# Moving the first expert's folds, merges and high parts behind the last routing in a fused attention and mixture-of-experts kernel

### What does this kernel compute?

```python
h = layernorm(x) * (1 + ca) + sa                  # x: 8 batches x 512 tokens x 256
x = x + ga * attention(h)                         # 16 heads, relative bias, causal
h = layernorm(x) * (1 + cb) + sb
scores = softmax(h @ Wg.T)                        # 8 experts
expert_weights, expert_indices = top_k(scores, 2)
expert_weights = expert_weights / expert_weights.sum(-1)
gates = (one_hot(expert_indices, 8) * expert_weights[..., None]).sum(axis=1)
h1 = h @ W1[e].T + (h @ A1[e].T) @ B1[e].T + b1[e]      # each W is 256 x 512, rank of A, B is 16
h3 = h @ W3[e].T + (h @ A3[e].T) @ B3[e].T + b3[e]
g = silu(h1) * h3
y_e = g @ W2[e].T + (g @ A2[e].T) @ B2[e].T + b2[e]
x = x + gb * sum_e gates[e] * y_e
```

### What was edited?

The folds, merges and high parts of the first expert are taken out of the "end" steps and put at the start of the expert stage, behind the routing of the last batch in the queues of TensorE, ScalarE and VectorE. In SyncE's queue the loads of the second expert's weights and low parts, and of the biases, are moved from step 4 to step 10 of "end", behind the store of `x1` at step 9; `low_clear` says that GpSimd has cleared a low part's buffer.

```diff
--- before.py
+++ after.py
@@ -512,12 +512,16 @@
                 elif kind == "end" and i == 4:
 
                     sp.wait_ge(pv_done, 4 * B)
-                    for e in range(2):
-                        for j in range(6):
-                            load_weights(sp, w_all, k, e, j)
-                    for e in range(2):
-                        sp.wait_ge(k.low_clear, e + 1)
-                        load_low(sp, low_d, k, e)
+                    for j in range(6):
+                        load_weights(sp, w_all, k, 0, j)
+                    sp.wait_ge(k.low_clear, 1)
+                    load_low(sp, low_d, k, 0)
+                elif kind == "end" and i == 10:
+
+                    for j in range(6):
+                        load_weights(sp, w_all, k, 1, j)
+                    sp.wait_ge(k.low_clear, 2)
+                    load_low(sp, low_d, k, 1)
                     sp.dma_start(k.b13[:], b13_all).then_inc(k.biases_in, 16)
                     sp.dma_start(k.b2_rows[:], b2.rearrange("e c -> (e c)").partition_broadcast(P).rearrange(
                         "p (e c) -> p e c", e=E)).then_inc(k.biases_in, 16)
@@ -729,10 +733,6 @@
                     values(kind, *part)
                 for name in step_tasks(kind, i, [AUX_END]):
                     task(kind, b, name)
-                if kind == "end" and i == 8:
-
-                    for j in range(6):
-                        fold(pe, k, 0, j)
 
         each_batch(pe, body)
 
@@ -823,9 +823,6 @@
         def body(kind, b):
             for i in range(STEPS):
                 turned, part = transposed_head(kind, b, i), values_part(kind, b, i - 1)
-                if kind == "end" and i == 14:
-                    for j in range(6):
-                        split_high(act, nc.scalar, k, 0, j)
                 if kind != "end":
                     exps(kind, b, i, (0,))
                 if turned:
@@ -1107,8 +1104,6 @@
                         dve.wait_ge(rows_free, B)
                         modulate(B)
                         modulate_end(B)
-                        for j in range(6):
-                            merge(dve, v, k, 0, j)
 
         written_out(body)
 
@@ -1374,6 +1369,8 @@
 
         pe.sem_inc(turned, 1)
         pe.sem_inc(y_ready, 1)
+        for j in range(6):
+            fold(pe, k, 0, j)
         n, base = tile_counts(pe)
         pe.wait_ge(rows_in, 16)
         turn()
@@ -1386,6 +1383,8 @@
 
     @block.scalar
     def _(act):
+        for j in range(6):
+            split_high(act, nc.scalar, k, 0, j)
         n, base = tile_counts(act)
 
         def take_high(g):
@@ -1451,6 +1450,8 @@
 
         dve.sem_inc(h_read, 4)
         dve.sem_inc(y_read, 1)
+        for j in range(6):
+            merge(dve, v, k, 0, j)
         for j in range(6):
             split_low(dve, v, k, 0, j)
         n, base = tile_counts(dve)
```

### What does the profiler show before the change?

The page is one execution under the profiler, slowest core; times in us unless marked ns, Lnnn a source line. Parts: engine busy times, 40 slices in busy tenths (PEclk is TensorE's granted clock), DMA queues, the critical chain, the costliest instruction groups (busy, mean ns, idle before and its releaser), DMA issues. The chain is left out here.

```text
span 1026.9 us, 22165 instructions
## 1 busy us (share of the span) xinstructions
PE 887.9 (86%) x6666; PEld 717.2 (70%) x6666; DVE 665.5 (65%) x2123; ACT 614.6 (60%) x1414; POOL 396.3 (39%) x402
## 2 busy tenths in 40 slices
PE   6589698998899989989989882349999999999996
PEld 3266475675666656756756661349999999999996
DVE  3687577867767877777778763425655655656553
ACT  2177477767767777776777760224655655555553
POOL 1042312412502423223223133225667667667445
PEclk9799899999999999999999996569999999999999
DMA  7787857646836946756476417456867857756543
GB/s 230 124 206 199 198 113 144 200 101 125 224 99 134 251 81 168 177 123 204 99 143 189 117 55 214 112 183 177 211 141 193 207 116 200 165 138 152 93 91 56
DMA packets 98034, 158.02 MB, mean 154 GB/s; under 512 B 12916, under 2 KB 58741, under 8 KB 97070
## 3 DMA queue, kind: packets, MB, share of 16 engines
q1 hardware_dynamic: 80862, 124.13, 48.7%
q0 software_dynamic: 17104, 33.10, 14.0%
HBM read 104.23 MB, written 65.76 MB: 166 GB/s over the span
## 5 line engine op out<-in xcount | busy, mean ns | idle before, releaser
L785 ACT ACTIVATE probs<-s_bank,neg_max 128x512 f32<-128x512 f32 (+3 forms) x512 | 256.8, 543 | 100.7 <-DVE neg_max L1069 98.8
L1069 DVE CUSTOM_DVE_ANT_0 s_bank<-s_bank,bias_w 128x512 f32<-128x512 f32 (+3 forms) x512 | 240.5, 511 | 13.4 <-PE s_bank L615 12.8
L636 PE MATMUL t_bank<-ident,probs 128*128 128x128 f32 x1280 | 208.5, 278 | 18.4 <-DVE probs_t L1078 10.8
L615 PE MATMUL s_bank<-k_st,q_st 128*128 128x512 f32 (+3 forms) x512 | 171.7, 378 | 30.6 <-DMA k_st<-qk_d 13.2
L636 PEld LDWEIGHTS t_bank<-ident,probs 128*128 128x128 f32 x1280 | 144.2, 142 | 53.3 <-DVE probs_t L1078 20.6
L1355 PE MATMUL s_bank<-x_hi,w_hi 128*128 128x256 f32 x560 | 158.5, 283 | 1.5 <-DVE x_lo L1461 1.5
L1355 PE MATMUL s_bank<-x_lo,w_hi 128*128 128x256 f32 x560 | 159.2, 284 | 0.0
L1355 PE MATMUL s_bank<-x_hi,w_lo 128*128 128x256 f32 x560 | 158.7, 283 | 0.0
L794 ACT COPY probs_t<-t_bank 128x512 f32<-128x512 f32 (+1 forms) x256 | 124.6, 487 | 48.1 <-PE t_bank L636 48.0
L615 PEld LDWEIGHTS s_bank<-k_st,q_st 128*128 128x128 f32 x512 | 87.9, 192 | 73.0 <-ACT probs L785 36.6
L1516 POOL DMA_INDIRECT out_x<-y_sb,goal x70 | 110.3, 1576 | 39.1 <-issue 22.1
(11 more groups left out here) (199 smaller groups left out, 1619.8 us busy)
## 6 DMA issues: line engine op xcount, KB each, us to landing
q_st<-qk_d SPq DMA_DIRECT2D x128, 128.0 KB
k_st<-qk_d SPq DMA_DIRECT2D x128, 128.0 KB, 4.5
rows_d<-pad_d SPq DMA_DIRECT2D x24, 521.0 KB, 6.5
raw<-in_w_all SPq DMA_DIRECT2D x48, 256.0 KB, 3.2
tile_m<-rows_d SPq DMA_DIRECT2D x35, 265.0 KB, 3.3
tile_x<-rows_d SPq DMA_DIRECT2D x36, 256.0 KB, 3.3
qk_d<-part_hi SPq DMA_DIRECT2D x32, 256.0 KB, 4.0
qk_d<-part_lo SPq DMA_DIRECT2D x32, 256.0 KB, 4.7
```

What stands on the lines that cost most here:

```text
L615: mm = pe.matmul(s_bank[n % 4][:, col:col + w], q_st[m][:, hl, j * P:(j + 1) * P], k_st[m][:, hl // 2, 0:w], start=True, stop=True)
L636: mm = pe.transpose(t_bank[n % 2][:, col:col + P], probs[h % 4][:, src:src + P], k.ident[:])
L785: nc.scalar.activation(probs[i % 4][:, P_AT[j]:P_AT[j] + w], s_bank[(3 * i + slot) % 4][:, col:col + w], ACT.Exp, bias=neg_max[:, i % 4, j ...
L1069: v.tensor_tensor_reduce(s, s, k.bias_w[:, i, T - w:T], -1.0, BIG, ALU.add, ALU.min, neg_max[:, i % 4, j:j + 1]).then_inc(biased, 1)
```

### How fast was the old version?

| | before |
|---|---|
| median of 3 runs | 1029.38 us (1028.26 to 1029.56) |
| profiled execution, its own time | 1029.02 us |
| its span in the trace | 1026.9 us |
| TensorE busy | 887.9 us (86%) |
| VectorE busy | 665.5 us (65%) |
| ScalarE busy | 614.6 us (60%) |
| GpSimd busy | 396.3 us (39%) |

### Faster or slower?

Change in run time: -1.5%.

| | before | after |
|---|---|---|
| median, shared series of four runs | 1029.10 us (1028.26 to 1029.56) | 1017.17 us (1013.74 to 1018.58) |
| profiled execution, its own time | 1029.02 us | 1016.36 us |
| its span in the trace | 1026.9 us | 1014.4 us |

The ratio is 0.985 (95% interval 0.9808 to 0.9892): faster by 11.9 us. The median lies 0.7 us above the range that was given.

A forecast was written before the change was run, and what follows sets the result against it. No engine full between last attention batch and first expert tile; a chain stalled in TensorE's queue sets the end. 17.25 - 0.2 (handover) - 0.7 (scatters, late loads) gives about 16.3 us off: 1013.1 us, between 1010.8 and 1016.5.

The forecast's parts named there:

- the range that was given: Whole kernel's time: 1013.1 us expected, between 1010.8 and 1016.5 us, chance 0.94 for faster by over 0.2%.
- The turn comes 17.25 us sooner, less 0.2 us for the handover: Last batch's rows on TensorE: with folds moved, the turn starts when rows are ready, 17.25 us earlier less about 0.2.
- Everything behind it moves up as much: Router, scatters and first tile's load, behind the turn: all should come earlier by as much as the turn.
- Scatters and late loads give back 0.7 us: Eight scatters before the first tile: merges and late loads landing beside them cost some 0.7 us of the gain.
- Merges were to slow the scatters as the writing of the low parts did: First scatter took 1.12 us beside low-part writes against 0.96 for the last; with merges too, about twice as long.
- The delay of the first tile by 20 us: Late second-expert loads and merges beside the scatters delay the first tile 20 us, about 1033 us; slower had chance 0.03.
- Folds, merges and splits stay hidden beside the scatters: Beside the scatters: folds, merges and splits through near 652 us, first tile's rows near 663 us, so they stay hidden.
- The loads' move lets the folds begin early: Second expert's loads no longer ahead of the first's low parts, so folds can begin near 642 us.
- The expert stage has the same work: Expert stage, after the chain: its work is the same as before.

### Why the direction and the mechanism were right, and the size too large

The main cause of the measured gain is the one that was forecast: TensorE no longer stands in the folds for the first expert's low parts while the last batch's rows are ready. The wait of the turn behind the rows fell from 17.25 to 0.14 us, and the time from the last projection to the first expert tile from 56.06 to 41.29 us in one profile and 40.25 us in another, so by 14.8 and 15.8 us. Moving the folds, merges and high parts alone cut it to 45.98 us, moving the loads alone to 49.60 us. With the folds, merges and high parts moved, the loads in the old order and one wait of SyncE taken out, it was 41.62 us.

Point by point:

- **The turn comes 17.25 us sooner, less 0.2 us for the handover.** Measured 17.11 us. Right.
- **Everything behind it moves up as much.** This is the step that failed. The prediction carried over 12.65 us from the turn to the first scatter; the changed kernel needs 14.31 us, in both of its profiles. The term missed, 1.66 us, is TensorE's clock, for which the sum had nothing. In the kernel before, the folds ran just ahead of the turn and router: they began at a granted clock of 0.50, and by the logits it was 1.00. After the change TensorE has done nothing for 7.26 us before the turn, the clock is at 0.50 (1.2 GHz), and sixteen small matmuls for the logits take 3.58 us in place of 1.95. With 56 matmuls in that gap whose results nobody reads they took 1.95 us again at a clock of 1.00, with the DMA engines just as full (share 1.12 beside 1.09), so it was not the loads that slowed them. The Trainium skill, "TensorE: Matmul & The Clock Gate", in Part 1 on the clock gate, says that the array's default is half rate, 1.2 GHz, and that activity releases it to 2.4 GHz; this trace agrees, with its 0.50 and 1.00.
- **Scatters and late loads give back 0.7 us.** The eight scatters took 10.84 us in place of 10.36, and from there to the tile 8.88 and 7.84 in place of 8.69. Together +0.7 and -0.4 us: the size held in one profile, and by luck, as the reason given for it did not. Merges were to slow the scatters as the writing of the low parts did. The three scatters that began beside the merges took 1.11, 0.96 and 0.96 us, the two beside the writing of the low parts 1.28 and 1.50 us; before, the two beside the low parts took 1.12 and 1.35 us, of which the prediction read only the first. With the folds moved and the loads in their old order VectorE stood idle beside the first scatter (647.95 to 649.06 us), and it took 1.11 us all the same. The delay of the first tile by 20 us, its way to a slower kernel, did not come.
- **Folds, merges and splits stay hidden beside the scatters.** The low parts were written by 653.48 us, the tile's turn came at 666.40. Right.
- **The loads' move lets the folds begin early.** True, but that is not what it was worth. With the old order of loads the stretch is 4.7 to 5.7 us longer, because the store of `x1`, attention's result, then stands behind all loads, and SyncE waits for it (17.5 us) before it issues the pads, filler rows which the first tile needs: 36.8 us after the last projection in place of 26.9. With only this wait of SyncE taken out, and the loads in the old order, the stretch is 41.62 us. In the kernel before, the wait lay hidden behind the late router, and the prediction did not see that it would come next.
- **The expert stage has the same work.** It has, but its time is not fixed: 348.00 us in the first profile, 346.84 us in the second, 346.88 us before. In the first one the last output scatter began 6.83 us after the last matmul, else 4.95 us. The end of attention came at 623.96 us before and at 625.11 and 625.81 us after.

In the first pair of profiles, before and after, the books close: -17.11 (wait of the turn), +1.66 (turn and router, of it 1.63 the logits at half clock), +0.48 (scatters), +0.19 (to the tile) and +0.01 for the rest make -14.77 us in the stretch. The end of attention 1.15 us later and the expert stage 1.12 us longer leave -12.5 us of span. These last two have no cause in the change that a run showed; they lie inside what executions of the same code differ by (end of attention 623.50 to 629.10 us over eight profiles of kernels that issue the same work up to there). The median then lay 0.7 us above the range of 1010.8 to 1016.5 us in the first series, and inside it (1014.52 us) in the second; over the eight executions of both it is 1014.9 us. When the range was given, three runs of the kernel before were known, which differed by 1.3 us; sixteen later ones of it spread over 10.1 us.

What stays open: keeping the clock up with the 56 idle matmuls saved 2.44 us ahead of the first scatter, but the first tile's turn came 40.92 us after the last projection, against 41.29 and 40.25 us. The scatters then landed 8.24 us after the last had been issued, in place of 6.28 and 5.17. So the load of the first tile's rows left 38.2 us after the last projection, beside 38.7 and 37.6 us, although the scatters had been issued sooner. With the second expert's weights moved out of their way as well, the DMA share over the scatters was 0.64 in place of 1.09, and the landing took 5.27 us. This fits DMA engines that are full (busy share 1.0 to 1.1 through the router and scatters in the first profile of the change, where it had been 0.0 to 0.65 before). The Trainium skill, "DMA: Bandwidth & Descriptors", under "Issuing engines are not separate DMA queues", says that transfers started by SyncE, ScalarE or GpSimd end up on the same 16 DMA engines and interleave; the shares of 0.64 and 1.09 over the same scatters, with the loads of SyncE moved away and beside them, agree. One profile each does not settle it, since the change itself once had 5.17 us with all loads in flight.

### What carries over to other kernels?

Work that waits for a load should not stand ahead of a chain that does not need it in an in-order queue: find the row where the chain's input is ready and the row where its consumer starts; the difference, here 17.1 us, is what moving that work is worth at most. Then ask what the moved work did for the chain (here it raised TensorE's clock, 1.7 us) and which hidden wait ends next when the chain comes sooner (here SyncE's wait for a store behind 3 MB of weight loads, 4.7 to 5.7 us). Where executions differ by several us, compare the stretch that was changed, event to event in each trace, and not the totals alone.

### What did the runs show of the hardware that was not expected?

The sixteen logit matmuls with eight columns each cost 1.95 us at a clock of 1.00 and 3.58 us at 0.50, nearly the full factor of two, though they move only 128 columns in all; their 128x128 weight loads, 3.48 of 3.70 us busy in the window of the changed kernel beside 1.86 us at a clock of 1.00, scale with the clock too:

```profile
634.90:638.60 3.70, 3.58 (x16) 3.48 (x16) 0.00 (x0) 0.04 (x1) 0.00 (x0) 0.50 1.09 264
```

With the same 56 matmuls put ahead of the turn, the clock stayed at 1.00 through the logits in one profile and fell within them in another (0.70 over 632 to 635 us, logits 3.09 us), though in both TensorE had stood for no more than 0.73 us at a time since those matmuls. And the kernel before spread over 10.1 us in sixteen executions on one chip, while the stretch from turn to first scatter, with the folds moved, came out at 14.31 to 14.33 us in four profiles.
